# FFN weight rounding split over VectorE, ScalarE and GpSimd, with first statistics and scales reordered

## The diff under test

The two index vectors are loaded behind x. DVE takes the first batch's statistics before it counts the indices. POOL issues five of the gathers of gate rows before the inverse root of the first batch. The used-column products of gate and up move from POOL to DVE; that of down stays on POOL. DVE computes the gate scales before the first rotation, and those of up and down behind it. The division by the scale and the magnitude go to ACT (Copy with a scale per row, then Abs with a scale of 2^20) instead of five passes on POOL; the clamp, the addition and the subtraction stay on POOL, over pieces of the same width. The loop of ACT (and of no other engine) over the first three batches is unrolled, with the work for up and down behind the first and the second batch.

```diff
@@ block.sync
-            sp.dma_start(upi[:, :], upi_d.partition_broadcast(P)).then_inc(on("idx_in"), 16)
-            sp.dma_start(dni[:, :], dni_d.partition_broadcast(P)).then_inc(on("idx_in"), 16)
             sp.dma_start(wuq, wuq_d).then_inc(on("wuq_in"), 16)
...
             sp.dma_start(x[:, 0:TB, :], xv[:, 0:TB, :]).then_inc(on("x_in"), 16)
+            sp.dma_start(upi[:, :], upi_d.partition_broadcast(P)).then_inc(on("idx_in"), 16)
+            sp.dma_start(dni[:, :], dni_d.partition_broadcast(P)).then_inc(on("idx_in"), 16)
@@ block.gpsimd
+            def gather_rows(m, w, first, last):
+                for j in range(first, last):
+                    po.indirect_dma_start(mats[m][3][0:C1, j * D:(j + 1) * D], None, w,
+                                          bass.IndirectOffsetOnAxis(ap=didx[:, j:j + 1], axis=0)
+                                          ).then_inc(on(f"rows_in{m}"), 16)
             po.wait_ge(on("p_set"), 4)
+            po.wait_ge(on("wukv_in"), 32)
+            gather_rows(0, fg_d, 0, 5)
             po.wait_ge(on("ve0"), 1)
...
-            for m, w in enumerate((fg_d, fu_d)):
-                for j in range(J1):
-                    po.indirect_dma_start(...).then_inc(on(f"rows_in{m}"), 16)
+            gather_rows(0, fg_d, 5, J1)
+            gather_rows(1, fu_d, 0, J1)
...
             po.wait_ge(on("w_ev"), USED_JOB)
-            for m, (parts, rows, width, w2, _) in enumerate(mats):
-                po.wait_ge(on("fd_in") if m == 2 else on(f"rows_in{m}"), 16 if m == 2 else 16 * J1)
-                used = (dn_used if m == 2 else up_used)[0:parts, :]
-                for j in range(rows):
-                    w = w2[0:parts, j * width:(j + 1) * width]
-                    ins = po.tensor_tensor(w, w, used, ALU.mult)
-                ins.then_inc(on("grid_w"), 1)
+            po.wait_ge(on("fd_in"), 16)
+            for k in range(KD):
+                half = raw_dn[:, k * I1:(k + 1) * I1]
+                ins = po.tensor_tensor(half, half, dn_used[:, :], ALU.mult)
+            ins.then_inc(on("grid_w"), 1)
             for m, (parts, rows, width, w2, q) in enumerate(mats):
-                po.wait_ge(on("grid_s"), m + 1)
+                po.wait_ge(on("grid_a"), m + 1)
                 cut = width if m < 2 else width // 2
...
-                link(each(lambda j, g, f, o: po.tensor_tensor(
-                    f, f, wtmp[0:parts, m, 1, j:j + 1].broadcast_to([parts, cut]), ALU.mult)))
-                if m:
-                    po.wait_ge(on("grid_q"), m)
-                link(each(lambda j, g, f, o: po.tensor_scalar(g, f, 1e30, 0.0, ALU.min, ALU.max)))
-                link(each(lambda j, g, f, o: po.tensor_scalar(g, g, 2.0, 1.0, ALU.mult, ALU.mult)))
-                link(each(lambda j, g, f, o: po.tensor_tensor(g, g, f, ALU.subtract)))
-                link(each(lambda j, g, f, o: po.tensor_scalar(g, g, RND, 1.0, ALU.mult, ALU.mult)))
-                link(each(lambda j, g, f, o: po.tensor_scalar(g, g, RND * RND, SUB, ALU.min, ALU.max)))
-                link(each(lambda j, g, f, o: po.tensor_tensor(f, f, g, ALU.add)))
+                pieces = [slice(i, i + cut) for i in range(0, rows * width, cut)]
+                for c_ in pieces:
+                    ins = po.tensor_scalar(mag[0:parts, c_], mag[0:parts, c_], RND * RND, SUB, ALU.min, ALU.max)
+                link(ins)
+                for c_ in pieces:
+                    ins = po.tensor_tensor(w2[0:parts, c_], w2[0:parts, c_], mag[0:parts, c_], ALU.add)
+                link(ins)
                 if m:
                     po.wait_ge(on("w_ev"), LAST_JOB)
-                each(lambda j, g, f, o: po.tensor_tensor(o, f, g, ALU.subtract)).then_inc(on("grid_q"), 1)
+                for c_ in pieces:
+                    ins = po.tensor_tensor(q[0:parts, c_], w2[0:parts, c_], mag[0:parts, c_], ALU.subtract)
+                ins.then_inc(on("grid_q"), 1)
@@ block.scalar
             through(1, 4 * B)
-            with act.Fori(0, B - 1) as b:
+            def weight_grid(m):
+                parts, rows, width, w2, _ = mats[m]
+                act.wait_ge(on("grid_s"), m + 1)
+                for j in range(rows):
+                    w = w2[0:parts, j * width:(j + 1) * width]
+                    ins = fn(w, w, ACT.Copy, scale=wtmp[0:parts, m, 1, j:j + 1])
+                ins.then_inc(on("grid_t"), 1)
+                act.wait_ge(on("grid_t"), m + 1)
+                if m:
+                    act.wait_ge(on("grid_q"), m)
+                fn(mag[0:parts, 0:rows * width], w2[0:parts, :], ACT.Abs, scale=RND).then_inc(on("grid_a"), 1)
+
+            weight_grid(0)
+            for b in range(B - 1):
                 attend(b, True)
+                if b < 2:
+                    weight_grid(b + 1)
             attend(B - 1, False)
@@ block.vector (first_stats itself is unchanged, moved up)
+            v.wait_ge(on("x_in"), 16)
+            v.wait_ge(on("p_set"), 6)
+            first_stats(0, TB)
             v.wait_ge(on("idx_in"), 32)
             v.tensor_copy(up_used[:, :], upi[:, :])
...
-            v.wait_ge(on("x_in"), 16)
-            v.wait_ge(on("p_set"), 6)
-            first_stats(0, TB)
             v.wait_ge(on("rstd0"), 1)
             normalise(0, 0, "a_xn")
...
-            rotate(0)
+            def weight_scales(m):
+                parts, rows, width, w2, _ = mats[m]
+                w = w2[0:parts, :].rearrange("p (j d) -> p j d", j=rows)
+                amax, w_inv = (wtmp[0:parts, m, i, 0:rows] for i in range(2))
+                if m == 2:
+                    v.wait_ge(on("grid_w"), 1)
+                else:
+                    v.wait_ge(on(f"rows_in{m}"), 16 * J1)
+                    link(tt(w, w, up_used[0:parts, :].unsqueeze(1).broadcast_to([parts, rows, width]), ALU.mult))
+                link(v.tensor_reduce(amax, w, AX.X, ALU.max, apply_absolute_value=True))
+                link(ts(wsc[0:parts, m, 0:rows], amax, 1.0 / FP8_MAX, None, ALU.mult))
+                v.reciprocal(w_inv, wsc[0:parts, m, 0:rows]).then_inc(on("grid_s"), 1)
+
             v.wait_ge(on("xs_rest"), 16)
             first_stats(TB, NT)
-            for m, (parts, rows, width, w2, _) in enumerate(mats):
-                amax, w_inv = (wtmp[0:parts, m, i, 0:rows] for i in range(2))
-                v.wait_ge(on("grid_w"), m + 1)
-                link(v.tensor_reduce(amax, w2[0:parts, :].rearrange("p (j d) -> p j d", j=rows), AX.X, ALU.max, apply_absolute_value=True))
-                link(ts(wsc[0:parts, m, 0:rows], amax, 1.0 / FP8_MAX, None, ALU.mult))
-                v.reciprocal(w_inv, wsc[0:parts, m, 0:rows]).then_inc(on("grid_s"), 1)
+            v.wait_ge(on("w_ev"), USED_JOB)
+            weight_scales(0)
+            rotate(0)
+            weight_scales(1)
+            weight_scales(2)
             v.wait_ge(on("grid_s"), 3)
             tt(wsc[0:C1, 1, :], wsc[0:C1, 1, :], cnt_1[:, :], ALU.mult).then_inc(on("wsc"), 1)
```

More of the change, by code:

```diff
@@ L433, in _ @@
                 po.tensor_copy(half[:, :, 1, h, 1, :], half[:, :, 0, h, 0, :]).then_inc(on("wqr2"), 1)
-            for m, w in enumerate((fg_d, fu_d)):
-                for j in range(J1):
-                    po.indirect_dma_start(mats[m][3][0:C1, j * D:(j + 1) * D], None, w,
-                                          bass.IndirectOffsetOnAxis(ap=didx[:, j:j + 1], axis=0)
-                                          ).then_inc(on(f"rows_in{m}"), 16)
+            gather_rows(0, fg_d, 5, J1)
+            gather_rows(1, fu_d, 0, J1)
             po.wait_ge(on("ve0"), 2)
@@ L454, in _ @@
+            for k in range(KD):
+                half = raw_dn[:, k * I1:(k + 1) * I1]
+                ins = po.tensor_tensor(half, half, dn_used[:, :], ALU.mult)
+            ins.then_inc(on("grid_w"), 1)
             for m, (parts, rows, width, w2, q) in enumerate(mats):
-                po.wait_ge(on("grid_s"), m + 1)
+                po.wait_ge(on("grid_a"), m + 1)
                 cut = width if m < 2 else width // 2
-                pieces = [(j, i, i + cut) for j in range(rows) for i in range(j * width, (j + 1) * width, cut)]
@@ L1215, in _, with first_stats @@
             ins.then_inc(on("wkr2"), 1)
+            def first_stats(lo, hi):
+                for n in range(lo, hi):
+                    ins = v.bn_stats(st6[:, n, :], x[:, n, :])
+                link(ins)
+                for n in range(lo, hi):
+                    ins = v.bn_aggr(mv[:, n, :], st6[:, n, :])
+                link(ins)
+                ts(ve[:, lo:hi], mv[:, lo:hi, 1:2].squeeze(2), EPS, None, ALU.add).then_inc(on("ve0"), 1)
+            v.wait_ge(on("x_in"), 16)
+            v.wait_ge(on("p_set"), 6)
+            first_stats(0, TB)
             v.wait_ge(on("idx_in"), 32)
```

## What the kernel has to compute

```python
def _qlinear(qx, scale_x, scale, W, idx, out_idx=None):
    Wr = W[:, idx]
    w_scale = jnp.max(jnp.abs(Wr), axis=1, keepdims=True) / FP8_MAX
    qw = _fp8(Wr / w_scale)
    y = qx * scale_x @ (qw * w_scale).T * scale
    if out_idx is not None:
        y = y[:, out_idx]
    return y
```

```python
x = x + L0_xattn(_layernorm(x), ctx, seg)      # four batches, one after the other
x = x + L0_ffn(_layernorm(x), w_gate, w_up, w_down, up_idx, down_idx)
x = x + L1_xattn(_layernorm(x), ctx, mask)
x = x + L1_ffn(_layernorm(x), gate_w, w_gate, w_up, w_down, sw_gate, sw_up, sw_down)
```

## Baseline

| What | us |
|---|---|
| median of 3 runs | 466.0 (464.84 to 467.87) |
| the profiled execution, its own time | 466.15 |
| its span in the trace | 464.4 |
| busy: PE, DVE, ACT, POOL | 365.4, 295.1, 149.2, 170.6 |
| 60 to 90 us, two stretches of 15: PE busy | 7.04, 7.49 |
| the same: DVE busy | 8.24, 10.32 |
| the same: POOL busy | 15.00, 13.96 |
| the same: granted clock of PE, share of full speed | 0.90, 0.64 |
| 90 to 165 us: POOL busy in each stretch of 15 | 14.31, 14.65, 14.31, 14.51, 14.56 |
| x of the first batch: from the start of its issue (6.27) to landing | 12.6 |

### One profiled run, no edit

The page is one execution under the profiler, slowest core; times in us unless marked ns, Lnnn a source line. Parts: engine busy times, 40 slices in busy tenths (PEclk is TensorE's granted clock), DMA queues, the critical chain, the costliest instruction groups (busy, mean ns, idle before and its releaser), DMA issues.

```text
span 464.4 us, 7155 instructions
## 1 busy us (share of the span) xinstructions
PE 365.4 (79%) x2511; PEld 256.9 (55%) x2511; DVE 295.1 (64%) x668; ACT 149.2 (32%) x281; POOL 170.6 (37%) x277
## 2 busy tenths in 40 slices
PE   4499970888799796874426777999995999999776
PEld 2476640666686684733223556677772656566445
DVE  2961729688877868579999976755664344444243
ACT  2274330210301206525445361244432222223121
POOL 2057299999999994000000001211124111110000
PEclk9999996899989899786576555599997999999899
DMA  7994100110000000049993006000002699999952
GB/s 187 273 246 115 33 2 0 15 60 0 0 0 1 0 1 1 1 125 298 251 292 68 1 12 196 25 0 23 23 0 59 201 317 297 270 276 257 253 138 90
DMA packets 43402, 51.17 MB, mean 110 GB/s; under 512 B 6257, under 2 KB 40977, under 8 KB 43153
## 3 DMA queue, kind: packets, MB, share of 16 engines
q1 hardware_dynamic: 41761, 47.17, 39.5%
q0 software_dynamic: 1616, 3.68, 3.0%
HBM read 48.73 MB, written 2.10 MB: 109 GB/s over the span
## 4 chain that ended last, share of the span: by engine, by line
PE 52%; DVE 23%; issue 9%; POOL 6%; SPq 4%; ACT 3%; DMA 3%; DVEq 1%; POOLq 0%
PE PS L896 10%; PE PS L922 5%; PE PS L657 5%; PE PS L855 5%; PE PS L881 3%; PE PS L695 2%; PE PS L701 2%; SPq L345 2%; PE PS L644 2%; DVE arena L1321 2%; PE PS L940 2%; PE PS L944 2%; DMA arena<-in_L_xattn_W_qr 2%; POOL raw L437 2%; POOL arena L437 2%
## 5 line engine op out<-in xcount | busy, mean ns | idle before, releaser
L896 PE MATMUL PS<-arena 128*128 128x256 bf16 x432 | 52.7, 273 | 0.0
L481 POOL TENSOR_TENSOR rstd<-ve,cst 128x2 f32 x12 | 8.7, 734 | 110.9 <-DVE ve L1189 110.9
L896 PEld LDWEIGHTS PS<-arena 128*128 128x128 bf16 x432 | 42.4, 98 | 5.0 <-issue 0.4
L510 POOL DMA_INDIRECT arena<-xn_scratch,toki x17 | 16.4, 963 | 62.0 <-PE PS L906 53.8
L1273 DVE TENSOR_TENSOR arena<-PS,cst 128x512 f32<-128x512 f32 x32 | 21.8, 689 | 22.2 <-PE PS L644 20.1
L657 PE MATMUL PS<-arena 128*128 (+1 forms) x128 | 33.2, 418 | 0.0
L1565 DVE TENSOR_SCALAR arena<-PS,wslot 128x256 f32<-128x256 f32 x16 | 7.7, 484 | 39.9 <-PE PS L944 39.9
L644 PE MATMUL PS<-arena 96*128 96x256 f32 x128 | 29.7, 384 | 1.4 <-ACT arena L1002 1.4
L657 PEld LDWEIGHTS PS<-arena 128*128 128x128 f32 x128 | 27.2, 217 | 4.3
L962 ACT COPY arena<-PS 128x512 f32<-128x512 f32 (+3 forms) x34 | 18.8, 553 | 28.3 <-PE PS L616 12.9
L644 PEld LDWEIGHTS PS<-arena 96*128 96x128 f32 x128 | 23.8, 190 | 6.8 <-ACT arena L1002 2.7
(11 more groups left out here) (273 smaller groups left out, 869.3 us busy)
## 6 DMA issues: line engine op xcount, KB each, us to landing
arena<-in_L_ffn_w_gate SPq DMA_DIRECT2D x12, 704.0 KB, 10.9
arena<-in_L_ffn_w_up SPq DMA_DIRECT2D x12, 704.0 KB, 12.6
arena<-in_L_ffn_w_down SPq DMA_DIRECT2D x12, 448.0 KB, 11.6
arena<-in_L_ffn_w_down SPq DMA_DIRECT2D x24, 128.0 KB, 10.2
slot<-in_L_ffn_w_gate SPq DMA_DIRECT2D x4, 704.0 KB, 11.3
slot<-in_L_ffn_w_up SPq DMA_DIRECT2D x4, 704.0 KB, 12.6
arena<-in_L_xattn_W_o SPq DMA_DIRECT2D x1, 2048.0 KB, 18.1
slot<-in_L_ffn_w_down SPq DMA_DIRECT2D x4, 448.0 KB, 12.1
```

The lines of the kernel that those rows point to most:

```text
L510: po.indirect_dma_start(xs[:, g % RING, :], None, xn_d, bass.IndirectOffsetOnAxis(ap=toki[:, g % NG:g % NG + 1], axis=0)).then_inc(on(f"xs ...
L896: ins = mm(PS[:, n * D:(n + 1) * D], DT[:, u, n * P:(n + 1) * P], ysp[:, u, q, :], start=False, stop=False, skip_group_check=True)
```

## Timing with the edit

Run time went down by 4.2%.

The changed kernel took 449.54 us (median of 4 runs, 447.53 to 454.52) against 466.94 us for the kernel before beside it (median of 4 runs); the ratio is 0.9584, 95% interval 0.9521 to 0.9647. One of the four runs, 454.52 us, was in a slower state; the ratio, like the ratios of the experiments, is formed without such a run, and the other three have a median of 447.58 us, against 449 to 459 us forecast. In the profiled executions the span went from 464.4 to 445.6 us, 18.8 us less.

A forecast was written before the change was run, and what follows sets the result against it. Where the change acts, VectorE was taken to pace the kernel, held by a GpSimd queue in front of the attention loop. Sum: 466.0 - 12.3 - 1.0 = 452.7 us, say 453, range 449 to 459 us.

The forecast's parts named there:

- the wait is a GpSimd queue in front of the attention loop: Before the second batch: PE stands 14.01 us because VectorE, in the FFN weight scales, waits 8.28 us for GpSimd's products.
- The size of that term: Second batch's turn: products moved to VectorE and earlier gate scales bring it near 69.7 us instead of 82.05, 12.3 us gained.
- The clock behind the gap: After PE's idle time before the second batch: about 1 us may follow from the lower TensorE clock that followed it.
- GpSimd's rounding: GpSimd's chain of weight roundings, ending at 177.10 us just before PE's use: shortening it pays nothing directly.
- under 1 us per batch: Attention batches: under 1 us each may follow from fewer GpSimd operations beside the rotations; not in the sum.
- The rival for slower: At all three scales, VectorE's small multiplies are held by GpSimd, costing some 19 us: 472 us; slower by over 1%, 0.03.

## Review

### Why the prediction was right in its direction and too small

**The main cause.** Before, VectorE stood 8.28 us for GpSimd's products with the masks of used columns and then had an 88x8 multiply held for 6.39 us, while GpSimd finished the rest of them; TensorE stood 14.01 us for the next batch's normalised tokens. The change takes the two big products to VectorE, 2.28 us each, and puts the first set of scales into VectorE's idle time ahead of the first rotation, so that the second batch is turned at 67.71 us instead of 82.05. With only this put back, TensorE stood 13.58 us again and the kernel took 462.9 us (0.9814 of the kernel before, beside it), against 449.5 as changed (0.9584); in the profiled executions the span was 461.3 against 445.6 us, 15.7 of the 18.8. This step of the prediction, that the wait is a GpSimd queue in front of the attention loop and comes off whole, was right.

**The size of that term.** It was put at 12.3 us and measured 14.3. The prediction let x land near 19 us, as before, the counting end near 35 and the rotation start near 49. But moving the index vectors behind x also brings x forward: it landed by 15.43 us, the counting ended at 32.3 and the rotation started at 45.27. Nor did the order matter: with transfers, statistics and gathers as before, the rotation started at 46.02 us, the turn came at 67.45, and the kernel took 447.7 us. What set the turn was no longer VectorE but the earlier PE work: the second batch's normalised tokens were ready at 65.2 us and PE came to them at 67.7.

**The clock behind the gap.** It was put at about 1 us and measured 2.6. With the products and scales put back, the batch that follows TensorE's idle time took 28.6 us at a granted clock of 0.84, against 26.0 us at 0.93 in the changed kernel; in both the clock also fell once at that batch's last tile.

**The step that failed: GpSimd's rounding "loses more than half its work, so shortening it pays nothing directly", with under 1 us per batch left out of the sum.** No engine waited for that rounding, before or after: its last pass ended at 177.10 us and PE took up that matrix at 180.22. Yet relieving GpSimd paid. Between the turn of the second batch and the first scores of the last one, three batches of attention took 88.0 us before and 82.9 as changed. The clock behind the gap is 2.6 us of these 5.1; the other 2.5 us is the relief, as the run with the products and scales put back, which keeps the gap and has the rounding split, took 85.5 us there: 3.9 us less in the last two batches, and 1.3 more in the first, where the clock fell once more. Once the gap is gone the relief is worth more. With the rounding put back on GpSimd and all else as changed, the kernel took 458.7 us (0.9746): the second batch was turned 4.3 us later, because one 0.41 us addition of the first rotation was held for 7.62 us beside GpSimd, and those three batches took 88.8 us. With GpSimd's start also moved behind the rotation it took 453.2 us (0.9704, 0.9617 to 0.9791, which still touches the interval as changed), with the early turn and 89.3 us for the three batches, 6.4 more than as changed.

What the relief changes is mostly how often TensorE's clock falls. Apart from the low clock behind the gap, the granted clock fell in two of the three batches before, and in two and in three of them in the two runs just named. With the rounding split it fell in one of three, in the changed kernel and in each of four edits of it. That was not always the same one: with the old order of transfers it was the second (30.8 us at 0.94, with GpSimd busy for only 18.4), in the others the first. So the changed kernel is not rid of the low clock; in these traces it meets it less often.

The way it costs is shown in the run with GpSimd's start moved: a VectorE division takes 2.5 us longer (3.69 against 1.22), TensorE stands for 4.05 us instead of 1.58, and the transposes and matmuls after it take 2.8 us more (1.97 and 5.51 us against 1.09 and 3.62), part of it at the lower of the two clock levels. In the kernel before, a milder case stands at the last tile of the third batch: the division took 1.72 us, TensorE stood 2.08 us, and the same group of transposes took 1.75 us instead of 1.09, as two lines of its timeline show:

```profile
155.35 1.72 DVE L1323 TENSOR_TENSOR arena<-arena 128x1024 f32<-128x1024 f32 x1
...
157.13 1.75 PE L651 MATMUL PS<-cst,arena 128*128 128x128 f32 x8 [2.08 <-DVE arena L1323]
```

The changed kernel has such a case too, in its first batch: 1.70 us, 2.06 us and 1.77 us.

It is not GpSimd's load as such. With stand-in passes over a dead tile, of the same kinds and to a busy GpSimd of 28.9 us in a batch of 29.6, the kernel took 448.1 us (0.9562), the three batches 83.6 us, and the clock stayed at 1.00 in its last two batches.

**The rival for slower** (small multiplies held at all three sets of scales, 472 us) did not happen. One hold remained, 3.47 us, in the rotation; the multiplies took 0.17 us. Beside the last two GpSimd was waiting for ScalarE (from 50.7 to 68.55 us); beside the first it ran small operations of the inverse root (44.77 to 47.47 us), which did not hold it. Its mechanism was real all the same: 7.62 us in the run with the rounding back on GpSimd.

**The sum.** 12.3 and 1.0 were forecast, 13.3 us. Measured in the profiled executions: 14.3 at the turn, 2.6 for the clock behind the gap and 2.5 for the relief of GpSimd, together 19.5 us at the last batch's first scores (the terms are rounded), of which 0.7 is lost later; 18.8 us at the end. All three terms were too small, the first by 2.0 us, the second by 1.6, and the third stood at nothing.

**What stays open.** Why GpSimd's true rounding passes held VectorE at moments that made PE wait, and the stand-ins of the same kinds did not. The longest holds (6.39, 7.62 and 3.69 us, and a 0.17 us operation that took 2.52 us) all stand where GpSimd runs one group of tensor-tensor operations into the next without waiting for the first to be complete; beside rounding passes that do wait for each other no VectorE operation took over 0.8 us more than its least time. But an addition also took 3.47 us beside a single group of two long products, so this reading does not cover every case, and it was not tried alone. Nor is it shown when TensorE's clock falls: behind waits of 1.58 us the transposes were slow in some batches (with the old order of transfers, 1.68 us) and not in others (1.09 us). As each kernel has one trace, differences of a few us between single batches can be chance.

### What to carry to other kernels

Look for the engine whose queue stands in front of a loop's first hand-over, and for idle time of the waiting engine before that: taking over two products of 2.28 us each, one of them in such idle time, took off 14.3 us. Work on GpSimd that nothing waits for is not free beside a VectorE chain on the path: count what it holds there, and what TensorE's clock then adds (2.5 us with the gap, 6.4 without), before putting it at nothing. And when a transfer is moved back in a queue, move everything that stood behind it forward in the sum.

### What the runs showed of the hardware

- VectorE operations on SBUF, with two inputs or very small, were held here for far longer than one GpSimd instruction. An 88x8 multiply took 6.39 and 6.38 us in two kernels, against 0.17; an addition of 128x256 took 7.62 us, against 0.41, across two GpSimd instructions of about 1.65 us and most of eight of about 0.6 us. The Trainium skill, "SBUF — State Buffer", section "Who interferes with whom", says that a VectorE instruction with two SBUF inputs contends with a GpSimd instruction that reads SBUF, and that the loser fully blocks for the whole instruction. The traces agree for the additions, whose inputs are both in SBUF, that the operation is blocked; how long is decided by the measurement, and here the block outlasted several GpSimd instructions (7.62 us). The 88x8 multiply has one tensor input and was held as well.
- VectorE operations with one operand in PSUM were not held: the 24 multiplies of the rotations in the attention took 0.675 to 0.693 us in both kernels, beside GpSimd or not, while the additions beside them, both inputs in SBUF, ranged from 0.41 to 1.15 us.
